# The fourth Fourier tile of the preceding batch moves from the first pair of heads to the end of V

### What does this kernel compute?

```python
def attn(x, ...):                         # x is layernormed
    Q, K, V = heads(x @ Wq.T + bq), heads(x @ Wk.T + bk), heads(x @ Wv.T + bv)
    scores = einsum('bhld,bhud->bhlu', Q, K[:, :, idx_k]) * scale
    M = scores.max(-1) - scores.mean(-1)
    _, top_idx = top_k(M, u)              # u = 45 of 1024 rows
    attn = softmax(einsum('bhud,bhld->bhul', Q[top_idx], K) * scale)
    ctx = broadcast(V.mean(rows)); ctx[top_idx] = attn @ V
    return ctx @ Wo.T + bo
def ffn(x, ...):
    return real(ifft(fft(x) @ w)) + bias
x = x + attn(layernorm(x), ...)
x = x + ffn(layernorm(x), ...)
```

### What was edited?

The fourth tile's matmuls and the fifth tile's turn go behind the eighth V tile, ahead of the wait for `rsel`. The fourth tile's low part goes behind the fifth of VectorE's six top-k rounds, its eviction and the fifth tile's low part ahead of the spreading of the gathered queries. The orders of both rings follow.

```diff
-    FOURIER_AT = {0: (3,), 4: (4,), 5: (5,), 6: (6,), 7: (7,)}
-    FOURIER_V = {2: 0, 4: 1, 6: 2}
+    FOURIER_AT = {4: (4,), 5: (5,), 6: (6,), 7: (7,)}
+    FOURIER_V = {2: 0, 4: 1, 6: 2, 7: 3}
...
-            o += [("x2", t) for t in range(4)] * left
+            o += [("x2", t) for t in range(5)] * left
             o += [("qt", 0), ("qt", 1), ("qt", 2), ("qt", 3), ("p", 0, 0), ("p", 0, 1)]
-            o += [("x2", 4)] * left
...
-            o += [("k", 2), ("k", 3), ("k", 4)] + [("f", 3)] * left
+            o += [("k", 2), ("k", 3), ("k", 4)]
...
-                v_out(7), left_norm(4)
+                v_out(7), left_norm(4), left_hi(4)
...
                 pT_out(0)
-                left_hi(4)
...
                 p_turn(0)
-                left_f(3), left_x2(4)
...
                     if r == 4:
-                        left_bn(4)
+                        left_bn(4), left_lo(3)
...
-                left_out(2), left_lo(3)
+                left_out(2)
...
+                left_out(3), left_lo(4)
                 spread_q(0), spread_q(1)
...
                 row_max(0), k_lo(2), qt_lo(2), recip(0), row_max(1), qt_lo(3), k_lo(3), recip(1), k_lo(4)
-                left_out(3), left_lo(4)
```

### What did one profiled run look like?

How to read it: one execution, slowest core, us unless ns; L and a number is a source line. 1 busy time by engine, 2 the same in 40 slices (tenths; PEclk the granted TensorE clock), 3 DMA queues, 4 the chain that set the end, 5 groups by cost and what they waited for, 6 DMA issues and landing times. The chain is left out here.

```text
span 2594.7 us, 38282 instructions
## 1 busy us (share of the span) xinstructions
PE 2423.0 (93%) x13376; PEld 1944.5 (75%) x13376; DVE 1567.3 (60%) x3301; ACT 1275.1 (49%) x2111; POOL 1112.2 (43%) x1496
## 2 busy tenths in 40 slices
PE   6988999999999999999999999999999999999995
PEld 5776878777787877778787777878777787877873
DVE  2465665657566575756657575665757566575653
ACT  2436363544636355463645536364553636445361
POOL 2112544435344453534445363443535344353435
PEclk8999999999999999999999999999999999999997
DMA  4533334342533434244343424435243443424313
GB/s 133 188 100 58 111 109 121 107 121 62 135 112 112 118 115 116 67 125 119 108 126 111 99 86 118 119 109 129 94 110 97 117 116 109 125 76 112 103 36 114
DMA packets 185573, 281.70 MB, mean 109 GB/s; under 512 B 30639, under 2 KB 101423, under 8 KB 184359
## 3 DMA queue, kind: packets, MB, share of 16 engines
q1 hardware_dynamic: 164423, 252.40, 30.5%
q0 software_dynamic: 20960, 26.85, 7.6%
HBM read 184.59 MB, written 161.68 MB: 133 GB/s over the span
## 5 line engine op out<-in xcount | busy, mean ns | idle before, releaser
L665 POOL TENSOR_SCALAR vep<-mv 128x1 f32<-128x1 f32 (+1 forms) x262 | 52.8, 202 | 823.6 <-DVE mv L1334 813.7
L1043 PE MATMUL dense<-xT,w_q 128*128 128x512 f32 x1536 | 386.0, 400 | 3.4 <-ACT q_phase L893 1.7
L1043 PE MATMUL dense<-w_v,xT 128*128 128x512 f32 x1536 | 374.4, 396 | 12.3 <-ACT v_rows L934 12.3
L1043 PE MATMUL dense<-w_g,x2T 128*128 128x512 f32 x1440 | 357.1, 397 | 16.1 <-DVE k_pairs L1573 11.5
L1043 PEld LDWEIGHTS dense<-w_v,xT 128*128 128x128 f32 x1536 | 281.5, 188 | 71.8 <-ACT v_rows L934 15.6
L1043 PEld LDWEIGHTS dense<-w_g,x2T 128*128 128x128 f32 x1440 | 264.5, 188 | 92.1 <-DVE k_pairs L1573 14.2
L1043 PEld LDWEIGHTS dense<-xT,w_q 128*128 128x128 f32 x1536 | 279.9, 189 | 67.4 <-ACT q_phase L893 7.9
L697 POOL DMA_INDIRECT x_rows<-q_phase,sidx x128 | 200.8, 1569 | 290.3 <-ACT q_phase L893 156.9
L1043 PE MATMUL dense<-xT,w_k 128*128 128x512 f32 x1152 | 288.6, 399 | 20.1 <-DVE dtmp L1445 20.1
L1043 PEld LDWEIGHTS dense<-xT,w_k 128*128 128x128 f32 x1152 | 210.4, 189 | 78.2 <-DVE dtmp L1445 34.9
L1573 DVE SCALAR_TENSOR_TENSOR k_pairs<-dense,bk_c,k_pairs 64x512 fp32r<-64x512 f32 x192 | 143.9, 750 | 169.8 <-ACT k_pairs L961 167.4
(11 more groups left out here) (133 smaller groups left out, 4251.8 us busy)
## 6 DMA issues: line engine op xcount, KB each, us to landing
stage<-in_x SPq DMA_DIRECT2D x128, 256.0 KB, 2.8
q_rows<-q_phase SPq DMA_DIRECT2D x128, 256.0 KB, 2.4
x<-x_rows SPq DMA_DIRECT2D x120, 256.0 KB, 2.8
out<-x SPq DMA_DIRECT2D x120, 256.0 KB, 2.0
q_phase<-x_rows SPq DMA_DIRECT2D x64, 256.0 KB, 2.9
prob<-x_rows SPq DMA_DIRECT2D x60, 256.0 KB, 3.8
row_b<-x_rows SPq DMA_DIRECT2D x16, 256.0 KB, 6.3
zero_rows<-x SPq DMA_DIRECT2D x2, 1024.0 KB, 6.3
```

Source lines behind the costliest of these rows:

```text
L1043: m = mm(dst, l, r, start=(n == 0), stop=(n == len(todo) - 1))
```

### What were the times without the change?

| | |
|---|---|
| median of 3 runs | 2596.29 us (2595.77 to 2602.08) |
| profiled execution | 2596.8 us, span 2594.7 us |
| TensorE matmul busy | 2423.0 us (93%) |
| VectorE busy | 1567.3 us (60%) |
| ScalarE busy | 1275.1 us (49%) |
| GpSimd busy | 1112.2 us (43%) |
| granted TensorE clock | 0.989 of full |

### What happened to the run time?

Run time went up by 10.0%.

The change makes the kernel slower: 2858.94 us (median of 4 runs, 2846.88 to 2866.62) against 2597.25 us (4 runs), a ratio of 1.0998 with a 95% interval of 1.0962 to 1.1033. That is 261.7 us, or 17.4 us for each of the 15 batches that carry a Fourier tile over. The profiled execution took 2846.9 us, and its granted clock was 0.945 as a mean, against 0.989 before.

The account below looks back on a forecast made before the run. The prediction took TensorE (93% busy) as the bound: 3.5 us for the bank wait plus 3.4 for the moved tile and turn, less 2.0 back at the pairs, is 4.9 us, times 15 about 73: 2669 us, range 2652 to 2683.

Parts of the forecast that it names:

- The step on the bank: Behind the last V tile: the moved tile waits for VectorE's eviction of the third tile, 3.9 us not 0.39, costing 3.5.
- The step on the pairs: At the first pairs: without tile and turn, the first V product starts at 1258.75, not 1260.75; 2.0 us come back.

### Why was the prediction wrong?

The direction was right and the size was not: 2669 us was forecast, in a range of 2652 to 2683, and 2858.94 us was measured. The slowdown of 261 us comes apart in three parts, by what the runs took away one after the other. Even with the largest part taken away the kernel stays above the range, at 2710.22 us.

**The main cause was not in the sum: two copies that collide with the gathers (148.7 us).** The prediction added up the moved tile, the wait for its bank and what comes back at the pairs of heads. It had no term for the gathers of the query rows, nor for the wait for the turned queries (`qtT`) behind them, and so put at nothing, without a reason, what became the largest cost. The change also evicts the fourth Fourier tile before the query rows are spread, and no longer at the pairs of heads. SyncE issues the next batch's two copies of 2 MB behind that tile's store, so they now go out 3 us after the first gather of query rows and not 16 us after the last. The gathers took 9.9 us to land as a median, against 2.3, and TensorE stood for up to 11.9 us a batch ahead of the first scores, 154.4 us in all against 12.3. With only the copies held back to the pairs, the changed kernel took 2710.22 us, the gathers landed in 2.4 us and the wait was 12.8 us. With only the copies issued early, the old kernel took 2717.46 us and the gathers landed in 10.0 us. The rival, that the new order on VectorE made qtT late by itself, fell by both.

That GpSimd issues the gathers and SyncE the copies does not keep them apart. The DMA packets in the trace of one batch of the changed kernel say more: the copies go as 64 packets of 64 KB, of 2.9 us each as a median (2.4 to 4.0), while a gather's packet of 768 bytes takes 36 ns as a median, no longer than before (46), and only starts late. That fits gathers which stand behind the copies' packets rather than move more slowly; no run took this apart. The Trainium skill, "DMA: Bandwidth & Descriptors", section "Issuing engines are not separate DMA queues", says that what either issues runs on the same 16 DMA engines and interleaves; the landing times agree.

**The step on the bank was right in its mechanism, and its price was not whole (73.7 us).** The forecast was that the moved tile waits for the eviction of the third tile, 3.9 us in place of 0.39. It waited for that, for 2.95 us: VectorE's last round did begin some 3.0 us later, but rsel, the selection of the top rows that stands ahead of the eviction, then took 0.90 us and not 1.93. The 15 waits came to 44.6 us. Emptying that bank one top-k round earlier, with the copies late, brought 73.7 us, or 4.9 a batch where the forecast had 3.5: 29 us more than the wait, while TensorE's busy time fell by 33.1 us and the mean granted clock rose from 0.963 to 0.976. That is the clock, which the prediction left out. With the copies late and the bank as changed, the moved tile took 4.34 to 5.49 us behind that wait in 11 of the 15 batches, and 3.02 or 3.03 in the other four, so a wait of this length does not always cost it.

**The step on the pairs was about right up to the first V product and failed behind it (what is left, 38.7 us with the moved work).** 2.0 us were to come back between the first K tile and the first V product. Means of 15 batches, in us:

| from start to start | kernel before | changed, copies late | the same, bank emptied early |
|---|---|---|---|
| last V tile to first K tile | 3.86 | 11.13 | 6.54 |
| first K tile to first V product | 25.64 | 23.91 | 23.98 |
| first V product to the next scores | 4.32 | 6.13 | 5.78 |

So 1.7 us do come back, but 1.8 and 1.5 are lost just behind. TensorE now stands 2.1 us until ScalarE has evicted the turned probabilities (`pT`), with a wait of 0.8 us just before it, and in one batch with the copies late the granted clock is 0.62 as a mean over the 8.3 us from there on. In the kernel before it is 1.00 at this place. With the bank emptied early the differences of the three rows add to 2.5 us a batch, 37 us in 15, which is what separates the two profiled spans (2631.7 and 2594.7 us). That this is where the 38.7 us lie is read from the trace; no run took the waits at the pairs away.

**The clock as a term.** In the changed kernel TensorE's busy time grew by 61.0 us with the same matmuls, a quarter of the slowdown. In the long wait of one batch the granted clock went from 1.00 to 0.50 while TensorE stood, and was 0.50 for some 6 us after it worked again; the K tile behind it took 4.99 us and not 3.0. In the kernel before, no wait of TensorE between 300 and 2450 us is longer than 1.13 us, and the granted clock there is 1.00 as a mean. The Trainium skill, "TensorE: Matmul & The Clock Gate", Part 1, has two levels, 1.2 and 2.4 GHz; the 0.50 and 1.00 of the stretches agree.

### What carries over to other kernels?

When an eviction moves forward, follow what it releases to the end of its chain: here a store, and behind the store, by program order alone, two large copies that nobody had written about in the change. Look at which small transfers that something waits for are in flight where bulk copies will now start, and tie bulk copies to the stretch that they should run in by a wait of their own. And where TensorE is nearly always busy, as here, a new wait can cost more than its length (44.6 us of waits cost 73.7): price the matmuls behind it at the low clock too.

### What did the runs show of the hardware that was not expected?

- Two copies of 2 MB from HBM to HBM in flight raised the landing of small gathers from 2.3 to about 10 us as a median, with up to 14.2; held back, 2.4. The gathers' own packets took no longer (36 ns against 46 as a median in one batch); they started later.
- Behind waits of about 2.95 us the same tile of 3.0 us took 4.34 to 5.49 us in 11 batches and 3.02 or 3.03 in four. Taking 44.6 us of such waits away returned 73.7 us.
- The same rsel instruction on VectorE took 1.93 us in 14 of the 15 batches of the kernel before that carry a Fourier tile over, where GpSimd had begun a row addition just ahead of it (1232.69 against 1232.81 in the batch shown). It took 0.90 us in the one batch where it began first (1080.68 against 1080.69), and 0.90 in all batches of the changed kernel, where it came 3 us later against the V tiles and GpSimd's additions were over (at 1340.09, rsel at 1340.58). No run took the overlap alone apart.
